# Graph and expert layers on one core: columns that TensorE streams in the sort and in the degrees laid out side by side

## The diff under test

In the sort, the product of one-hot and pieces is stored with the matmul index outermost, so each matmul streams 168 adjacent elements; the pieces are stored record by record; the high one-hot and its operands are kept twice, in adjacent pairs. In the degrees the tile one-hot and the weighted one-hot are stored the same way, with 50 tiles in place of 49 (150 columns); the node one-hot, which is the weight load there, keeps its layout. The operands of the degrees (tile and weights twice) are written once by ScalarE in the first stage, stored to DRAM and read back while the experts are chosen. Buffers of the counting stage move into `agg_t`, which is not in use yet.

```diff
@@ EdgeSort
-        self.hi = c.sb(ctx, name + "_hi", [P, HALVES, RANK_COLS], BF16)
-        self.high_of = c.sb(ctx, name + "_high_of", [P, HIGH, BATCH], BF16)
+        self.hi = c.sb(ctx, name + "_hi", [P, HALVES, RANK_COLS, TWICE], BF16)
+        self.high_of = c.sb(ctx, name + "_high_of", [P, HIGH, TWICE], BF16)
-        self.pick_hi = c.sb(ctx, name + "_pick_hi", [P, HIGH, BATCH], BF16)
+        self.pick_hi = c.sb(ctx, name + "_pick_hi", [P, BATCH, HIGH, TWICE], BF16)
-        self.moved = moved[:].rearrange("p (b f q c) -> p b f q c", b=4, f=PIECES, c=BATCH)
+        self.moved = moved[:].rearrange("p (b c q f) -> p b c q f", b=4, c=BATCH, f=PIECES)
@@ split_positions
-        nc.vector.scalar_tensor_tensor(self.hi[:], bits[:, 0], float(RUN), bits[:, 1], ALU.mult, ALU.add).then_inc(self.split, 1)
+        for i in range(TWICE):
+            last = nc.vector.scalar_tensor_tensor(self.hi[:, :, :, i], bits[:, 0], float(RUN), bits[:, 1], ALU.mult, ALU.add)
+        last.then_inc(self.split, 1)
@@ move_high
-        nc.vector.tensor_tensor(self.pick_hi[:], self.high_of[:],
-                                self.hi[:, h, cols].unsqueeze(1).broadcast_to([P, HIGH, BATCH]), ALU.is_equal).then_inc(self.hi_picked, 1)
+        nc.vector.tensor_tensor(self.pick_hi[:], self.high_of[:].unsqueeze(1).broadcast_to([P, BATCH, HIGH, TWICE]),
+                                self.hi[:, h, cols].unsqueeze(2).broadcast_to([P, BATCH, HIGH, TWICE]), ALU.is_equal).then_inc(self.hi_picked, 1)
...
-        nc.vector.tensor_tensor(self.moved[:, b], self.pick_hi[:].unsqueeze(1).broadcast_to([P, PIECES, HIGH, BATCH]),
-                                self.pieces[:, 0:PIECES, j:j + BATCH].unsqueeze(2).broadcast_to([P, PIECES, HIGH, BATCH]),
+        many = [P, BATCH, HIGH, PIECES // TWICE, TWICE]
+        nc.vector.tensor_tensor(self.moved[:, b].rearrange("p c q (g i) -> p c q g i", i=TWICE),
+                                self.pick_hi[:].unsqueeze(3).broadcast_to(many),
+                                self.pieces[:, j:j + BATCH].rearrange("p c (g i) -> p c g i", i=TWICE).unsqueeze(2).broadcast_to(many),
                                 ALU.mult).then_inc(self.moved_done, 1)
@@ add_up
-            last = nc.tensor.matmul(self.py[:, 0:SIDE], self.pick_lo[:, v, j], self.moved[:, b, :, :, j].rearrange("p f q -> p (f q)"),
+            last = nc.tensor.matmul(self.py[:, 0:SIDE], self.pick_lo[:, v, j], self.moved[:, b, j].rearrange("p q f -> p (q f)"),
@@ Counts, ScalarE
+            nc.scalar.activation(deg[:, DEG_TILE:DEG_NODE].rearrange("p (c i) -> p c i", i=TWICE),
+                                 self.tiles[1].unsqueeze(2).broadcast_to([P, COLS, TWICE]), ACT.Copy)
+            nc.scalar.activation(deg[:, DEG_NODE:DEG_WEIGHT], pieces[:, :, SRC_NODE], ACT.Copy)
+            nc.scalar.activation(deg[:, DEG_WEIGHT:].rearrange("p (c f i) -> p c f i", f=3, i=TWICE),
+                                 pieces[:, :, WEIGHT:WEIGHT + 3].unsqueeze(3).broadcast_to([P, COLS, 3, TWICE]), ACT.Copy).then_inc(doubled, 1)
+            act.wait_ge(doubled, 1)
+            act.dma_start(self.deg_in, deg).then_inc(deg_stored, 16)
+            act.wait_ge(deg_stored, 16)
@@ Degrees
-        self.tile = c.sb(ctx, "dg_tile", [P, 2, TILES, UNROLL], BF16)
-        self.weighted = c.sb(ctx, "dg_weighted", [P, 2, 3, TILES, UNROLL], BF16)
+        self.tile = c.sb(ctx, "dg_tile", [P, 2, UNROLL, BUCKETS], BF16)
+        self.weighted = c.sb(ctx, "dg_weighted", [P, 2, UNROLL, 3, BUCKETS], BF16)
...
-                nc.vector.tensor_tensor(self.tile[:, u], self.tile_of[:], src_tile[:, :, j].broadcast_to([P, TILES, UNROLL]),
-                                        ALU.is_equal).then_inc(made, 1)
+                nc.vector.tensor_tensor(self.tile[:, u].rearrange("p c (t i) -> p c t i", i=TWICE),
+                                        self.tile_of[:].rearrange("p (t i) -> p t i", i=TWICE).unsqueeze(1).broadcast_to([P, UNROLL, pairs_of, TWICE]),
+                                        src_tile[:, j].unsqueeze(2).broadcast_to([P, UNROLL, pairs_of, TWICE]), ALU.is_equal).then_inc(made, 1)
...
+                many = [P, UNROLL, 3, pairs_of, TWICE]
+                nc.vector.tensor_tensor(self.weighted[:, u].rearrange("p c f (t i) -> p c f t i", i=TWICE),
+                                        self.tile[:, u].rearrange("p c (t i) -> p c t i", i=TWICE).unsqueeze(2).broadcast_to(many),
+                                        weights[:, j].unsqueeze(3).broadcast_to(many), ALU.mult).then_inc(weighted, 1)
...
-                    last = nc.tensor.matmul(self.pd[:, 0:3 * TILES], self.node[:, u, :, j],
-                                            self.weighted[:, u, :, :, j].rearrange("p f t -> p (f t)"),
+                    last = nc.tensor.matmul(self.pd[:, 0:3 * BUCKETS], self.node[:, u, :, j],
+                                            self.weighted[:, u, j].rearrange("p f t -> p (f t)"),
@@ program
+            deg = c.sb(ctx_f, "deg", [P, DEG_LEN], BF16)
+            deg_fetch = Prefetch(c, "deg", [(deg[:], deg_in)])
             def while_choosing(block):
+                deg_fetch.both(block)
                 fetch.start(block)
```

More of the change, by code:

```diff
@@ L49 @@
 HIGH = UNITS * RUN
-DST_TILE, DST_NODE, SRC_NODE, WEIGHT, SRC_TILE = 0, 1, 2, 3, 6
+DST_TILE, DST_NODE, SRC_NODE, WEIGHT = 0, 1, 2, 3
+TWICE = 2
+DEG_TILE, DEG_NODE, DEG_WEIGHT, DEG_LEN = 0, 2 * COLS, 3 * COLS, 9 * COLS
 PIECES = 6
@@ L789, in tile_ids @@
 @phase
-def tile_ids(c, src_flat, dst_flat, ids_src, rec0, pieces, dst_tiles, src_cols, dst_cols, ew_cols):
+def tile_ids(c, src_flat, dst_flat, ids_src, rec0, pieces, dst_tiles, src_tiles, src_cols, dst_cols, ew_cols):
     nc = c.nc
@@ L842, in _ @@
             nc.vector.tensor_copy(dst_tiles[:], parts[:, 0])
-            nc.vector.tensor_scalar(pieces[:, DST_TILE], parts[:, 0], TILES - 1, None, ALU.min)
-            nc.vector.tensor_copy(pieces[:, DST_NODE:DST_NODE + 2], parts[:, 1:3])
-            nc.vector.tensor_copy(pieces[:, SRC_TILE], parts[:, 3]).then_inc(halved, 1)
+            nc.vector.tensor_scalar(pieces[:, :, DST_TILE], parts[:, 0], TILES - 1, None, ALU.min)
+            nc.vector.tensor_copy(pieces[:, :, DST_NODE:DST_NODE + 2].rearrange("p c f -> p f c"), parts[:, 1:3])
+            nc.vector.tensor_copy(src_tiles[:], parts[:, 3]).then_inc(halved, 1)
             dve.wait_ge(loaded_ew, 16)
-            nc.vector.tensor_copy(pieces[:, WEIGHT], ew[:, 0]).then_inc(halved, 1)
+            nc.vector.tensor_copy(pieces[:, :, WEIGHT], ew[:, 0]).then_inc(halved, 1)
             dve.wait_ge(halved, 2)
-            nc.vector.tensor_tensor(ew[:, 1], ew[:, 0], pieces[:, WEIGHT], ALU.subtract).then_inc(halved, 1)
+            nc.vector.tensor_tensor(ew[:, 1], ew[:, 0], pieces[:, :, WEIGHT], ALU.subtract).then_inc(halved, 1)
             dve.wait_ge(halved, 3)
-            nc.vector.tensor_copy(pieces[:, WEIGHT + 1], ew[:, 1]).then_inc(halved, 1)
+            nc.vector.tensor_copy(pieces[:, :, WEIGHT + 1], ew[:, 1]).then_inc(halved, 1)
             dve.wait_ge(halved, 4)
-            nc.vector.tensor_tensor(ew[:, 2], ew[:, 1], pieces[:, WEIGHT + 1], ALU.subtract).then_inc(halved, 1)
+            nc.vector.tensor_tensor(ew[:, 2], ew[:, 1], pieces[:, :, WEIGHT + 1], ALU.subtract).then_inc(halved, 1)
             dve.wait_ge(halved, 5)
-            nc.vector.tensor_copy(pieces[:, WEIGHT + 2], ew[:, 2]).then_inc(halved, 1)
+            nc.vector.tensor_copy(pieces[:, :, WEIGHT + 2], ew[:, 2]).then_inc(halved, 1)
             dve.wait_ge(halved, 6)
@@ L906, in products, with __init__, __call__ @@
         return last
+class Carve:
+    def __init__(self, flat):
+        self.flat, self.at = flat, 0
+    def __call__(self, n, dt):
+        words = n * (2 if dt == BF16 else 4) // 4
+        piece = self.flat[:, self.at:self.at + words]
+        self.at += words
+        return piece if dt == FP32 else piece.bitcast(dt)
 class Counts:
     BLOCK = RANK_COLS
-    def __init__(self, c, ctx, dst_flat, dst_tiles, src_tiles, consts, tab, unsorted, src_part):
+    def __init__(self, c, ctx, carve, dst_flat, dst_tiles, src_tiles, pieces, deg_in, consts, tab, unsorted, src_part):
         self.c, self.dst_flat, self.consts, self.unsorted, self.src_part = c, dst_flat, consts, unsorted, src_part
-        self.tiles = (dst_tiles, src_tiles)
+        self.tiles, self.pieces, self.deg_in = (dst_tiles, src_tiles), pieces, deg_in
+        self.deg = carve(DEG_LEN, BF16)
         self.tile_of = c.sb(ctx, "ct_tile_of", [P, BUCKETS, self.BLOCK], BF16)
-        self.hit = c.sb(ctx, "ct_hit", [P, 2, HALVES, 64, self.BLOCK], BF16)
+        self.hit = carve(2 * HALVES * 64 * self.BLOCK, BF16).rearrange("p (u h t c) -> p u h t c", u=2, h=HALVES, t=64)
         self.one = c.sb(ctx, "ct_one", [P, 1], BF16)
         self.cnt = c.sb(ctx, "ct_cnt", [P, 1], FP32)
-        self.ids = c.sb(ctx, "ct_ids", [P, 2, COLS], I32)
-        self.tile_ids = c.sb(ctx, "ct_tile_ids", [P, 2, COLS], I32)
```

(77 more changed lines are left out.)

## What the kernel has to compute

```python
x = x + gnn0(layernorm(x), edges by dst, edge_attr)     # msg = x[src] * (edge_attr @ W_edge), summed by dst
x = x + moe0(layernorm(x))                              # top 2 of 8 experts
# third layer: rows are src, columns are dst
deg  = segment_sum(edge_weight, src) + 1                # the degrees
dinv = rsqrt(deg)
h    = segment_sum(xw[dst] * (dinv[src] * edge_weight * dinv[dst]), src)   # needs the edges by src: the sort
x = x + mlp(h)
x = x + moe1(layernorm(x))                              # top 1 of 8 experts
```

## Baseline

| | |
|---|---|
| time, median of 3 (us) | 4887.02 (4882.91 to 4889.21) |
| profiled execution: its own time / its span (us) | 4886.98 / 4885.1 |
| busy us: PE, PEld, DVE, ACT, POOL | 3700.9, 2654.5, 2316.8, 875.1, 2302.0 |
| mean granted TensorE clock | 0.813 |
| sort matmuls (L1325), first and last start (us) | 262.5 to 1604.2 |
| degree matmuls (L1866), first and last start (us) | 1919.2 to 2145.7 |

### Its profile

One profiled execution on the slowest core, in us unless ns is written; L12 is line 12 of the kernel. 1 busy time (PEld: TensorE's weight loads), 2 busy tenths in 40 slices (PEclk: granted clock), 3 DMA queues, 4 the chain that ended last, 5 costly groups with the idle time before them and its releaser, 6 DMA issues. The chain is left out here.

```text
span 4885.1 us, 77203 instructions
## 1 busy us (share of the span) xinstructions
PE 3700.9 (76%) x19075; PEld 2654.5 (54%) x19076; DVE 2316.8 (47%) x5236; ACT 875.1 (18%) x2565; POOL 2302.0 (47%) x2251
## 2 busy tenths in 40 slices
PE   5488888989888885999980366666666899919992
PEld 5344444444444473569980244444444689919991
DVE  6666666676666365653334344444444341111112
ACT  0122222222222130013320000000000234403330
POOL 0366666666666456720007577777777200030004
PEclk9688888888888975569995677777777799959996
DMA  2655554443433165312226433333333421151114
GB/s 96 206 146 149 130 135 125 129 114 107 114 105 108 61 171 169 113 29 70 70 83 205 141 106 106 106 106 105 106 106 106 84 79 47 48 178 36 37 37 163
DMA packets 527338, 528.94 MB, mean 108 GB/s; under 512 B 204985, under 2 KB 450410, under 8 KB 526634
## 3 DMA queue, kind: packets, MB, share of 16 engines
q0 software_dynamic: 102880, 262.88, 18.9%
q1 hardware_dynamic: 253712, 137.04, 10.6%
q10 hardware_dynamic: 170554, 126.83, 8.6%
HBM read 404.45 MB, written 122.00 MB: 108 GB/s over the span
## 5 line engine op out<-in xcount | busy, mean ns | idle before, releaser
L1537 POOL DMA_INDIRECT e_rows<-xn,e_rec x832 | 921.1, 1107 | 637.4 <-DMA e_rec<-rec 425.5
L1618 PE MATMUL e_pa<-e_rows,e_pick 128*128 x1928 | 718.9, 528 | 568.5 <-DVE e_pick L1562 553.2
L1537 POOL DMA_INDIRECT e_rows<-y,e_rec x868 | 823.1, 948 | 310.2 <-issue 228.3
L1618 PEld LDWEIGHTS e_pa<-e_rows,e_pick 128*128 128x128 f32 x1928 | 463.7, 260 | 823.4 <-issue 751.5
L1618 PE MATMUL e_pa<-e_msg,e_pick 128*128 128x256 f32 x1856 | 614.0, 460 | 180.1 <-DVE e_msg L1558 179.5
L1618 PEld LDWEIGHTS e_pa<-e_msg,e_pick 128*128 128x128 f32 x1856 | 364.3, 218 | 401.9 <-DVE e_msg L1558 202.4
L1562 DVE TENSOR_SCALAR e_pick<-node_ids,e_rec 128x128 f32 x964 | 295.5, 374 | 486.1 <-SPq L1493 261.1
L2121 PE MATMUL x_po<-w,x_ht 128*128 x1744 | 402.9, 379 | 0.0
L1558 DVE TENSOR_TENSOR e_msg<-e_rows,e_pe 128x512 f32<-128x512 f32 x464 | 316.4, 682 | 159.3 <-PE e_pe L1607 157.8
L1607 PE MATMUL e_pe<-w_edge,e_attr 64*128 64x256 f32 x1856 | 371.7, 482 | 2.1 <-DVE so_moved L891 2.1
L1310 ACT ACTIVATE so_pick_lo<-iota,so_minus_lo 128x128 bf16<-128x128 f32 x832 | 249.8, 387 | 687.5 <-PE so_py L1325 484.0
(11 more groups left out here) (279 smaller groups left out, 5082.8 us busy)
## 6 DMA issues: line engine op xcount, KB each, us to landing
e_attr<-in_attr_pairs ACTq DMA_DIRECT2D x464, 64.0 KB
x_x<-xs SPq DMA_DIRECT2D x162, 128.0 KB
ys<-x_y ACTq DMA_DIRECT2D x162, 128.0 KB
e_rows<-y,e_rec POOLq DMA_INDIRECT x868, 2.8
xs<-zeros ACTq DMA_DIRECT2D x32, 424.0 KB
so_ids<-ids_src ACTq DMA_DIRECT2D x64, 208.0 KB
e_rows<-xn,e_rec POOLq DMA_INDIRECT x832
g_x<-x SPq DMA_DIRECT2D x98, 128.0 KB
```

Of the source, the lines that this page charges most:

```text
L1537: pool.indirect_dma_start(out=rows[:, u, k], out_offset=None, in_=table, in_offset=bass.IndirectOffsetOnAxis(ap=rb[:, u, k, row_word:row_w ...
L1618: last = nc.tensor.matmul(pa[u % 2][:, 0:D], pick[:, u % 2, k], moving, start=k == 0, stop=k == PAIR - 1)
```

## A guess before measuring

The prediction took TensorE, reading spread columns, to set the pace in sort and degrees, with GpSimd and VectorE the next bounds. Sum: 4887 - 155 (sort) - 45 (degrees) + 5 (additions) = 4,692 us, 8 in 10 within 4,625 to 4,785.

## Measured

Change in run time: -2.9%.

The kernel takes 4745.23 us (median of 3, 4743.24 to 4745.77) where it took 4887.02 us: ratio 0.971, 95% interval 0.9688 to 0.9732. That is 142 us less. The profiled execution spans 4740.9 us, 144.2 us less than before.

What follows compares the result with a forecast made beforehand.

Steps and rivals of the forecast that it cites:

- TensorE sets the pace, and a matmul falls to 80 to 140 ns: Sort and degrees: TensorE reading spread columns at 1.9 ns each limits both; side by side 80 to 140 ns a matmul.
- The sort takes 155 us off: First graph stage: 64 batches lose 2.3 to 3.1 us of TensorE each, 150 to 200 us; 155 us taken off.
- slow edge matmuls for what follows a batch: First graph stage: edge matmuls behind a sort batch start slow, 1.23 us instead of 0.70; part of this is saved.
- The discount because VectorE's own sort work stays: Sort: VectorE's own work stays in each slot, so not all of TensorE's 150 to 200 us saving shows.
- GpSimd's gathers, forecast as the next wall: First graph stage: 832 gathers need 921.1 us plus 212 us idle, about 1,133 us of a stage of about 1,350.
- VectorE keeps its pace on pairs of two elements: Sort and degrees: VectorE's operations on pairs of two elements keep 0.52 ns an element.
- The named way to a slower kernel: Pairs run at twice the time an element: degree group 4.9 us, sort adds some 100 us, about 4,960 us; slower 0.06.
- The degrees bind on VectorE: Degrees: VectorE at about 3.2 us a group bounds them, against 4.36 us of TensorE; 52 groups save about 60 us.
- The forecast of 3.2 us a group: Degrees: VectorE's 1375 + 1222 + 567 = 3,164 ns become about 3.2 us a group with 50 tiles for 49.
- The weight load from spread columns: Degrees: the node one-hot, still loaded from spread columns, may hold back some of the about 60 us saving.
- 45 us off for the degrees: Degrees: 45 us taken off of about 60 us saved; they still end about when GpSimd's scatter does.
- 5 us for the additions: Strided stores of pieces, a doubled write on ScalarE and a small load while experts are chosen add about 5 us.

## Afterwards

### Why the prediction was right in size and wrong in its parts

The forecast was 4,692 us (4,625 to 4,785), the kernel took 4745.23. The main cause of the measured gain is the one named: a sort matmul of 168 bf16 columns that lie 13 elements apart occupied TensorE for 316 ns (263.2 us busy for 832), side by side it takes 86 ns (71.6 us). Letting TensorE alone read spread columns again, with all other work of the change in place, gave 4948.98 us, 204 us more. The main reason that the gain is 142 us and not over 200 is a step that the forecast did not have: once VectorE no longer waited in the degrees, GpSimd could not issue its scatters beside it, and the dispatch became 55 us longer. The time lies within the range partly by luck, since two errors cancel.

- **TensorE sets the pace, and a matmul falls to 80 to 140 ns: right.** It measures 86 ns in the sort and 139 ns in the degrees (115.6 us for 832, at a granted clock of 0.50, the level of 1.2 GHz, against 0.90 on average in the sort's stage).
- **The sort takes 155 us off: right mechanism, too small a term.** The stage lost 206 us. TensorE's busy time there fell by 237 us: 192 us in the sort's matmuls and 49 us in the edge matmuls (the groups overlap a little). The 49 us go with the granted clock, 0.90 on average where it was 0.86. The prediction took slow edge matmuls for what follows a batch, from one batch; behind 44 of 62 they were fast (0.70 us for four), and in the two places looked at the clock granted was 1.00 where they were fast and 0.50 where they were slow (1.23 us). With the columns spread again the stage's clock is 0.85 and the slow edge matmuls are as many as before, so side-by-side columns bring this too; by what path is not shown. The discount because VectorE's own sort work stays was wrong: its busy time in the stage did stay (961 and 958 us), but its waits for TensorE's edge products and edge sums fell by 137 and 71 us, which is about what the stage lost. GpSimd's gathers, forecast as the next wall, have come near to it: they are busy for 906 us and idle with no record to end it for 230, together 1136 of the stage's 1209 us (before it was 1414, not about 1,350 as the prediction had it), and their wait for edge records fell from 278 to 57 us. That they now set the pace was not tried.
- **VectorE keeps its pace on pairs of two elements: right.** 2400 elements take 1396 ns, where 2352 took 1375. The named way to a slower kernel, twice the time an element, did not come. The 4,960 us named for it are not the sum of its terms: 4887 + 27 + 100 is 5014.
- **The degrees bind on VectorE: right, and faster than forecast.** Their matmuls span 152 us instead of 226. The forecast of 3.2 us a group summed the records of the three operations, which overlap; groups follow every 2.94 us. The weight load from spread columns did not hold them back: TensorE was idle for 53 us there, waiting for VectorE.
- **45 us off for the degrees, which "then still end about when GpSimd's scatter does": this step failed.** It took the scatter's time as given, whatever VectorE does. Before, VectorE stopped 1.3 us in each group of 4.4 us for TensorE, and the longest of the 98 scatters beside it took 2.10 us. After, its records show no stop, and one scatter lasts 145.9 us, until 0.85 us after VectorE's last group; the other 97 then run with nothing beside them. The dispatch takes 293 us instead of 238, so the term is +55 and not -45: 100 us off.
- **Shown by runs:** with the degrees put back, and VectorE waiting again, the kernel takes 4692.35 us, 53 us less than with the whole change. With the whole change and a pause of 0.2 to 0.3 us after each group it takes 4642.78 us. With the old operations but too little work on TensorE to make VectorE wait, a scatter is blocked for 144 us again, so the new access patterns are not the cause. What exactly lets a scatter in stays open: with the pause, half of the scatters pass at a step from one VectorE operation to the next without idle time, and with no pause but one more operation of 16 columns per group, one scatter passes per group.
- **5 us for the additions: right.** The part ahead of the first graph stage grew by 5.1 us; reading the degrees' operands back shows nowhere.

The sum, then, was missed by two errors that partly cancel: 51 us too little for the sort and 100 us too much for the degrees.

The Trainium skill, page "SBUF — State Buffer", section "Summary: rules for kernel authors", says that when a VectorE instruction has two SBUF inputs while the GpSimd instruction reads SBUF, the second one to issue blocks fully until the first finishes. The trace agrees that GpSimd is blocked beside operations with two SBUF inputs, but for 145.9 us, which is some 148 VectorE instructions (three every 2.94 us), rather than for one. That rule of the Trainium skill goes by the kind of operand; here a short sum of two SBUF operands let a scatter pass as well as a copy from PSUM did, one per 3.02 us, so the kind of operand alone does not tell when GpSimd gets in.

### What to carry to other kernels

Lay out the operand that TensorE streams so that one matmul's columns are adjacent, and move the awkward order to the engine that has slack; a busy time per matmul that goes with the number of columns and not with the clock is the sign to look for. Before a wait is taken from VectorE, look at what GpSimd issues beside it: here VectorE's waits, 68.5 us in all, let GpSimd issue 98 scatters beside the degrees, and losing them cost more than it gave. If VectorE is to run back to back beside indirect DMAs, give it a short pause per group on purpose (here that took 102 us off), and look at the longest instruction of a group (the maximum, not the median: 961 ns here) when a stage grows without cause.

### What the runs showed of the hardware that was not expected

- One indirect scatter on GpSimd was held up for 145.9 us while VectorE ran its operations back to back, with new and old access patterns alike (144.4 us).
- With 0.2 to 0.3 us without VectorE work per group two scatters passed per group, one of them (47 of 95) at a step between two VectorE operations without idle time, 0.92 us after the second began. One more VectorE operation of 16 float32 columns (0.16 to 0.17 us) let one pass, though VectorE's records show no idle time and wherever its operands lay.
- Columns spread 13 or 16 bf16 elements apart cost TensorE 1.9 ns each in two stages with different granted clocks (0.86 and 0.50), and a batch took 4.11 us at a clock of 1.00 and 4.12 us at 0.69; side by side they cost 0.51 ns (86 ns for 168, stage average of the clock 0.90) and 0.93 ns (139 ns for 150, at 0.50).
